# Moving 54 of the attention's exponentials from ScalarE to VectorE in an eight-core layer kernel

## What was changed

In jobs of 14 or 16 groups, and in one half of those of 8, one early group of four blocks has its exponential on VectorE instead of ScalarE, 54 groups in all, each in the part after the ffn. Q is scaled on evacuation so that a score is already in steps of 2^-23 of an octave: clamped and converted to an int32 it has the exponent of the result in its high bits and the fraction in its low ones. Six instructions make the exponential: clamp and convert (it frees the score slot, semaphore vX), mask of the fraction, mask of the exponent, and three steps of a cubic in the fraction, the last of them multiplied by the exponent (semaphore vE). One of the six is put into VectorE's order in each round, ahead of that round's unit and value-sum copies. Joins are put in when a running sum of estimated time (`credit`) is above zero. These groups' value products come last in their job, so the order of the value products is now a queue, and the waits on tAV count by it. The 54 groups write to two buffers of their own.

```diff
+OCTAVE = float(2 ** 23)
+QSCALE = OCTAVE / (32.0 * math.log(2.0))
+CUBIC = (39.94851265, -0.01282617, 0.09567761, 0.01131793)
+MARGIN = -math.log(2.0 / CUBIC[0])
+LOWEST, HIGHEST = -126.0 * OCTAVE, 127.0 * OCTAVE - 64.0
...
+NPD = 2
+X_PLACE = {1: (None, None), 2: (None, None), 3: (None, None), 4: (None, None), 8: (0, None), 14: (1, 1), 16: (1, 1)}
...
-    def score(self, desc, slot):
+    def score(self, desc, slot, on_dve=False):
         p, c, half, blocks, is_first, is_last = desc
         g = len(self.groups)
+        self.on_dve.append(on_dve)
+        self.exp_no.append(sum(1 for x in self.on_dve[:g] if x == on_dve))
+        if on_dve:
+            assert len(blocks) == 4 and not is_last
+            self.held_back.append(g)
+            self.parts_x += [("X", g, i) for i in range(6)]
+        else:
+            if is_first or not self.job_started:
+                self.av_open.add(g)
+                self.job_started = True
+            self.av_queue.append((g, g))
+            if is_last:
+                self.av_queue += [(x, g) for x in self.held_back]
+                self.held_back = []
+                self.av_close.add(self.av_queue[-1][0])
+                self.job_started = False
...
     def values(self, upto, fill=()):
         fill = list(fill)
-        while self.n_av <= min(upto, len(self.groups) - 1):
-            g = self.n_av
-            if self.groups[g][5]:
+        while self.av_queue and self.av_queue[0][1] <= upto:
+            g = self.next_values()
+            if g in self.av_open:
                 for item in fill:
                     self.emit(item)
                 fill = []
             self.pe.append(("AV", g))
-            self.n_av += 1
-            if self.groups[g][6]:
+            if g in self.av_close:
                 p, c, half = self.groups[g][:3]
                 self.dve.append(("A", self.groups[g][4]))
+                self.credit -= 0.45
...
-    def join_some(self, n):
-        if self.job_groups(self.n_av) >= 4:
-            self.dve += self.pending[:n]
-            self.pending = self.pending[n:]
+    def cost(self, item):
+        if item[0] == "join":
+            return (1.25, 0.85, 0.85)[item[2]]
+        return {"gate in": 1.5, "gate": 1.25}[item[0]]
+
+    def join_some(self):
+        ahead = self.av_queue[0][0] if self.av_queue else len(self.groups)
+        if self.pending and self.credit > 0.0 and (self.job_groups(ahead) >= 4 or len(self.pending) > 6):
+            self.credit -= self.cost(self.pending[0])
+            self.dve.append(self.pending.pop(0))
+
+    def exp_piece(self):
+        if self.parts_x:
+            item = self.parts_x.pop(0)
+            self.dve.append(item)
+            self.credit -= (1.25, 0.7, 0.7, 1.25, 1.25, 1.25)[item[2]]
...
         for r in range(n):
-            for d in descs[2 * r:2 * r + 2]:
-                g = self.score(d, self.turn % 3)
-                self.act.append(("E", g))
+            for i in range(2 * r, min(2 * r + 2, len(descs))):
+                d = descs[i]
+                on_dve = place[i] == X_PLACE[size[d[:3]]][d[2]] and len(self.groups) >= self.ngl + 24
+                g = self.score(d, self.turn % 3, on_dve)
+                if not on_dve:
+                    self.act.append(("E", g))
                 if g in self.late:
                     self.act.append(self.late[g])
                 self.turn += 1
+            self.exp_piece()
             want = max(len(todo) * (r + 1) // n, max(due[:r + 1]))
             self.values(len(self.groups) - LAG, todo[done:want])
-            self.join_some(1)
+            self.credit = min(self.credit + 1.65, 1.65)
+            self.join_some()
...
+    XI = at("XI", [128, 1024], I32, 175)
+    XM = at("XM", [128, 1024], I32, 179)
+    XP = at("XP", [128, 1024], F32, 183)
+    PD = [at(f"PD{i}", [128, 1024], BF16, 146.5 + 2 * i) for i in range(NPD)]
...
-        return PBF[g % NPF] if g < P.ngl else PB[(g - P.ngl) % NPB]
+        return (PBF if g < P.ngl else PD if P.on_dve[g] else PB)[P.ring[g]]
...
-                TE.wait_ge(aE, P.before[g] + 1)
+                old = P.before[g]
+                TE.wait_ge(vX if P.on_dve[old] else aE, P.exp_no[old] + 1)
...
-            TE.wait_ge(aE, g + 1)
-            if is_first:
+            TE.wait_ge(vE if P.on_dve[g] else aE, P.exp_no[g] + 1)
+            if g in P.av_open:
                 TE.wait_ge(gWhl, whl_no[p] + 1)
                 if job >= 1:
                     TE.wait_ge(vA, job)
-            opened = not is_first
+            opened = g not in P.av_open
...
-            if NPF <= g < P.ngl:
-                SE.wait_ge(tAV, g - NPF + 1)
-            elif g >= P.ngl + NPB:
-                SE.wait_ge(tAV, g - NPB + 1)
+            if P.prob_prev[g] is not None:
+                SE.wait_ge(tAV, P.av_at[P.prob_prev[g]] + 1)
             SE.activation(out=probs(g)[:, 256 * lo:256 * hi],
                           in_=PS[:, 1024 * P.slot[g] + 256 * lo:1024 * P.slot[g] + 256 * hi],
-                          func=AF.Exp, bias=-MARGIN, scale=1.0 / 32.0).then_inc(aE, 1)
+                          func=AF.Exp, bias=-MARGIN, scale=math.log(2.0) / OCTAVE).then_inc(aE, 1)
...
-                SE.copy(out=q_at(p, c), in_=unit_bank(u)).then_inc(aU, 1)
+                SE.activation(out=q_at(p, c), in_=unit_bank(u), func=AF.Copy, scale=QSCALE).then_inc(aU, 1)
...
-                VE.tensor_copy(out=q_at(p, c), in_=bank).then_inc(vU, 1)
+                VE.tensor_scalar(out=q_at(p, c), in0=bank, scalar1=QSCALE, scalar2=None,
+                                 op0=AOP.mult).then_inc(vU, 1)
...
+        def exp_part(g, part):
+            VE.drain()
+            if part == 0:
+                VE.wait_ge(tS, g + 1)
+                VE.tensor_scalar(out=XI, in0=PS[:, 1024 * P.slot[g]:1024 * P.slot[g] + 1024], scalar1=LOWEST,
+                                 scalar2=HIGHEST, op0=AOP.max, op1=AOP.min).then_inc(vX, 1)
+            elif part == 1:
+                VE.tensor_scalar(out=XM, in0=XI, scalar1=0x7FFFFF, scalar2=0x3E000000,
+                                 op0=AOP.bitwise_and, op1=AOP.bitwise_or)
+            elif part == 2:
+                VE.tensor_scalar(out=XI, in0=XI, scalar1=0x7F800000, scalar2=0x40000000,
+                                 op0=AOP.bitwise_and, op1=AOP.bitwise_xor)
+            elif part == 3:
+                VE.scalar_tensor_tensor(out=XP, in0=XM.bitcast(F32), scalar=CUBIC[1], in1=XM.bitcast(F32),
+                                        op0=AOP.add, op1=AOP.mult)
+            elif part == 4:
+                VE.scalar_tensor_tensor(out=XP, in0=XP, scalar=CUBIC[2], in1=XM.bitcast(F32),
+                                        op0=AOP.add, op1=AOP.mult)
+            else:
+                if P.prob_prev[g] is not None:
+                    VE.wait_ge(tAV, P.av_at[P.prob_prev[g]] + 1)
+                VE.scalar_tensor_tensor(out=probs(g), in0=XP, scalar=CUBIC[3], in1=XI.bitcast(F32),
+                                        op0=AOP.add, op1=AOP.mult).then_inc(vE, 1)
...
-            VE.wait_ge(tAV, P.job_last[job] + 1)
+            VE.wait_ge(tAV, P.job_av[job])
```

More of the change, by code:

```diff
@@ L8 @@
 BF16 = mybir.dt.bfloat16
+I32 = mybir.dt.int32
 AF = mybir.ActivationFunctionType
@@ L20 @@
 EPS = 1e-5
-MARGIN = 3.0
+OCTAVE = float(2 ** 23)
[3 more added lines that the diff above has]
+LOWEST, HIGHEST = -126.0 * OCTAVE, 127.0 * OCTAVE - 64.0
 SKIP_T = 65.0
@@ L104, in __init__ @@
         self.n_av = 0
+        self.on_dve, self.exp_no = [], []
+        self.av_queue, self.av_at, self.av_done = [], {}, 0
+        self.av_open, self.av_close = set(), set()
+        self.held_back, self.pair_av, self.prob_prev = [], {}, {}
+        self.ring, self.job_av = {}, {}
+        self.credit, self.parts_x = 0.0, []
         self.outs, self.pending = [], []
@@ L130, in emit @@
             self.dve.append(("U", item[1]))
+            self.credit -= 0.72
     def step_groups(self, p, c):
@@ L158, in score, with next_values @@
         return g
+    def next_values(self):
+        g = self.av_queue.pop(0)[0]
+        self.av_at[g] = self.av_done
+        self.av_done += 1
+        self.pair_av[self.groups[g][0]] = self.av_done
+        self.job_av[self.groups[g][4]] = self.av_done
+        return g
     def job_groups(self, g):
@@ L206, in rounds @@
         done = 0
+        size, place = {}, {}
+        for i, d in enumerate(descs):
+            place[i] = size.get(d[:3], 0)
+            size[d[:3]] = place[i] + 1
         for r in range(n):
-            for d in descs[2 * r:2 * r + 2]:
-                g = self.score(d, self.turn % 3)
-                self.act.append(("E", g))
+            for i in range(2 * r, min(2 * r + 2, len(descs))):
[4 more added lines that the diff above has]
+                    self.act.append(("E", g))
                 if g in self.late:
@@ L430, in build @@
                 self.pe.append(name)
-                self.n_av += kind == "AV"
+                if kind == "AV":
```

(35 more changed lines are left out.)

## The program it belongs to

```python
# x: (8, 4096, 1024), 16 heads of 64; one x[b] per core
def attn(x, W_kqv):
    k_, q_, v_ = split(x @ W_kqv.T, 3)
    score = einsum('bhsd,bhnd->bhsn', q, k) / sqrt(1024) + slope[h] * (n - s)   # slope 2^(-(h+1)/2)
    return einsum('bhsn,bhnd->bhsd', softmax(score), v)

def ffn(x):      # gf: a small net on the mean over the tokens
    out = x
    for _ in range(3):
        tf = sigmoid(gelu(gelu(gelu(out @ w1 + b1) @ w2 + b2) @ w3 + b3) @ w4 + b4)
        coupling = 0.1 + adaptive_range * (0.7 * gf + 0.3 * tf - 0.5) * 2.0
        out = out + coupling * twist(out)    # twist permutes and negates quarters
    return out

xn = layernorm(x)
x = x + attn(xn) * silu(ffn(xn))
```

## Baseline

| | |
|---|---|
| time, median of 3 | 1478.79 us (1478.63 to 1479.5) |
| span of the profiled execution, slowest core | 1504.0 us; the cores' spans lie between 1470.6 and 1504.0 us |
| busy, whole span | TensorE 1360.3 us (90%), ScalarE 1326.9 us (88%), VectorE 711.7 us (47%), GpSimd 302.7 us (20%) |
| exponentials of the attention's main part | 960 on ScalarE, 844.6 us busy |
| score products, value products | 325.5 us, 285.3 us busy on TensorE |
| chain that ended last | TensorE 69%, ScalarE 14%, waiting for nothing that shows 9% |

### Profiler output for the unedited kernel

How to read it: one execution, slowest core, us unless ns; L and a number is a source line. 1 busy time by engine, 2 the same in 40 slices (tenths; PEclk the granted TensorE clock), 3 DMA queues, 4 the chain that set the end, 5 groups by cost and what they waited for, 6 DMA issues and landing times.

```text
span 1504.0 us, 48421 instructions; the slowest of 8 cores (1470.6 to 1504.0 us)
## 1 busy us (share of the span) xinstructions
PE 1360.3 (90%) x17786; PEld 910.3 (61%) x17786; DVE 711.7 (47%) x1151; ACT 1326.9 (88%) x1970; POOL 302.7 (20%) x496
## 2 busy tenths in 40 slices
PE   4999999999999989699899999999999898988886
PEld 2656788888888866455565555555545555545453
DVE  5772375788888887312212133333233322234444
ACT  3786677889999986599999999999999999999996
POOL 3750053356565756200000000000000000000000
PEclk9887888889999999899999999999999999999998
DMA  8765000312323144221231022334221221113332
GB/s 241 211 131 91 30 1 16 99 58 71 100 62 109 58 134 109 101 76 42 65 65 51 23 72 72 87 95 117 81 65 44 65 65 44 44 44 93 98 87 64
DMA packets 127039, 119.68 MB, mean 80 GB/s; under 512 B 5472, under 2 KB 112224, under 8 KB 126560
## 3 DMA queue, kind: packets, MB, share of 16 engines
q1 hardware_dynamic: 124224, 105.45, 23.7%
q0 software_dynamic: 2592, 11.14, 4.6%
HBM read 92.06 MB, written 35.65 MB: 85 GB/s over the span
## 4 chain that ended last, share of the span: by engine, by line
PE 69%; ACT 14%; issue 9%; POOL 3%; DVE 2%; DMA 1%; DVEq 0%; ACTq 0%; SPq 0%; POOLq 0%
PE PS L1048 19%; PE PS L1064 14%; PE PS L1117 10%; PE PS L1027 10%; ACT PB L1233 10%; PE PS L1075 9%; PE PS L1019 3%; PE PS L1128 2%; PE PS L984 1%; ACT H L1289 1%; ACT H L1299 1%; ACT TY L1353 1%; ACT U L1260 1%; DVE AVS L1463 1%; ACT V L1255 1%
## 5 line engine op out<-in xcount | busy, mean ns | idle before, releaser
L1233 ACT ACTIVATE PB<-PS 128x1024 bf16<-128x1024 f32 (+2 forms) x960 | 844.6, 1126 | 24.4 <-PE PS L1048 24.0
L1048 PE MATMUL PS<-QR,KT 64*128 64x256 bf16 x3392 | 325.5, 273 | 49.4 <-ACT PB L1233 33.9
L1064 PEld LDWEIGHTS PS<-VB,PB 128*128 128x128 bf16 x6784 | 237.2, 97 | 93.5 <-issue 82.3
L1064 PE MATMUL PS<-VB,PB 128*128 128x66 bf16 x6784 | 285.3, 194 | 4.2 <-issue 3.8
L1048 PEld LDWEIGHTS PS<-QR,KT 64*128 64x128 bf16 x3392 | 124.4, 94 | 234.1 <-issue 208.5
L1027 PE MATMUL PS<-XB,WP 128*128 128x512 bf16 (+3 forms) x712 | 202.4, 376 | 12.1 <-DVE QR L1438 7.1
L1117 PE MATMUL PS<-H,W 128*128 128x256 bf16 x1536 | 194.5, 285 | 0.1
L1117 PEld LDWEIGHTS PS<-H,W 128*128 128x128 bf16 x1536 | 155.1, 102 | 24.8 <-issue 0.9
L1463 DVE COPY AVS<-PS 128x264 f32<-128x264 f32 x112 | 48.4, 432 | 241.2 <-PE PS L1064 241.2
L1278 ACT ACTIVATE H<-U,biases_s 128x256 bf16<-128x256 f32 x256 | 113.8, 517 | 6.5 <-DVE U L1576 4.5
L1289 ACT ACTIVATE H<-PS,biases_s 128x256 bf16<-128x256 f32 x192 | 80.6, 474 | 26.5 <-PE PS L1117 26.3
(11 more groups left out here) (139 smaller groups left out, 1738.2 us busy)
## 6 DMA issues: line engine op xcount, KB each, us to landing
XT<-x SPq DMA_DIRECT2D x32, 512.0 KB, 5.5
XF<-x SPq DMA_DIRECT2D x32, 512.0 KB, 4.7
g_s<-Y SPq DMA_DIRECT2D x32, 512.0 KB, 3.8
XJ<-x SPq DMA_DIRECT2D x64, 256.0 KB, 3.4
GJ<-g_s SPq DMA_DIRECT2D x64, 256.0 KB, 4.0
out<-SST SPq DMA_DIRECT2D x64, 256.0 KB, 2.3
WP<-wp POOLq DMA_DIRECT2D x7, 768.0 KB, 9.3
s_s<-SSTF SPq DMA_DIRECT2D x8, 256.0 KB, 5.1
```

What stands on the lines that cost most here:

```text
L1048: i = TE.matmul(PS[:, 1024 * P.slot[g] + 256 * b:1024 * P.slot[g] + 256 * (b + 1)], k_at(p, nt, nt + 1)[hh * 64:(hh + 1) * 64, :], q[hh * ...
L1064: i = TE.matmul(BANK[6][:, (2 * j + hh) * VW:(2 * j + hh + 1) * VW], probs(g)[:, b * 256 + j * 128:b * 256 + (j + 1) * 128], v_at(p, nt, n ...
L1233: SE.activation(out=probs(g)[:, 256 * lo:256 * hi], in_=PS[:, 1024 * P.slot[g] + 256 * lo:1024 * P.slot[g] + 256 * hi], func=AF.Exp, bias= ...
```

## On the chip

The edit cost 3.5% of the run time.

The changed kernel takes 1535.02 us (median of 5 runs, 1530.7 to 1618.31), the kernel before 1479.5 us beside it: a ratio of 1.0351, 95% interval 1.0327 to 1.0374.

A forecast was written before the change was run, and what follows sets the result against it. The prediction took ScalarE as the limit from about 650 us, with TensorE second. Of 50 us off ScalarE it counted 22 + 6 + 5 = 33 us as gain, to 1446 us, range 1432 to 1464.

The forecast's parts named there:

- ScalarE as the limit where the change acts: From about 650 us to the end ScalarE bounds the kernel, busy for 147.4 to 149.2 us of each 150 us.
- 50 us off ScalarE: 54 full exponentials of 0.93 us each leave ScalarE, the limiting engine: 50 us less work there.
- The sizes of the passes and VectorE's idle time: Six VectorE passes take at most 7.4 us a group, 400 us in all; VectorE is busy 230 of 750 us.
- so there is room for it: VectorE, busy for 230 of the 750 us from 700 to 1450 us, can take the passes.
- The first pass alone holds a score slot: Only the first VectorE pass holds a slot, for about one and a third ScalarE groups; ScalarE has two other slots.
- TensorE as a second limit that leaves some 33 of the 50 us: TensorE, same work as before, idle for 66 us of 700 to 1450 us, lets only 33 of 50 us through.
- The 33 us of gain: 22 us from 900 to 1350 us, 6 us from the 250 us before, 5 us from the rest.
- Each of the 54 groups costs a blocked turn of about 1.25 us: VectorE passes ahead of copies block TensorE and ScalarE, eating all 50 us: about 1490 us; slower had chance 0.08.

## Review

### Why the prediction was wrong

The forecast was 33 us faster; it came out 53 us slower (1532.2 us against 1479.5). The main cause is VectorE's passes: at their full length of 1,024 elements they cost 60 us, by standing in its one queue ahead of what TensorE needs (1532.2 us with them, 1471.7 with passes over 128 elements, same order of instructions and waits). The forecast's sum had nothing for this. The relief of ScalarE, in the sum with 33 us, was worth 7. Point by point:

**ScalarE as the limit where the change acts: right.** With the full exponentials of the kernel before cut evenly, each by 64 of its 1,024 elements, and nothing else changed, the kernel took 1442.84 us, 0.9751 of the time before (0.9727 to 0.9775).

**50 us off ScalarE: its saving was somewhat smaller.** Over the attention of core 0 it was busy for 828.7 us before and 792.4 after, 36 us less. A started-again exponential takes 1.02 us where one in an unbroken row takes 0.93, and there were more of the former.

**The sizes of the passes and VectorE's idle time: right; "so there is room for it": wrong.** Four passes took 1,225 ns and two 694, 6.3 us a group under the bound of 7.4; VectorE was busy for 591 of the attention's 898 us. The time was there, and the passes cost 60 us all the same: a sum of idle time says nothing of what waits behind a pass. The Trainium skill, "VectorE: DVE Perf Modes", section "Mode 2×_2P", says that a 32-bit operation with one tensor input, out of SBUF, goes at twice the rate and one with two tensor inputs can't; the 694 ns of the masks and 1,225 ns of the cubic's steps agree.

**"The first pass alone holds a score slot", and no harm from it: right.** Score products waited for that pass 0.6 us in the whole run of the slowest core.

**TensorE as a second limit that leaves some 33 of the 50 us: too strict for an even relief.** The even cut takes 41 us from ScalarE (busy for 787.3 us in the attention of core 0, before 828.7) and brought 37 us. In the four pairs of heads (7, 1, 6 and 0) that hold 32 of the 54 groups TensorE was then busy for 446 of 476 us and ScalarE for 468.

**The 33 us of gain: the step that took a saving in 54 lumps for an even one, and failed.** Relief in a lump is worth little in this pipeline. With the six passes cut to 128 elements, so that they took little of VectorE's time, the kernel took 1471.8 us: 7 us gained. With the same 54 groups' exponentials left on ScalarE and 52 of them cut to 64 elements, and no VectorE pass at all, it took 1469.0: 11 us gained of the 33 that ScalarE was busy less. Its idle time rose by 23 us, and all of that lies before the seven exponentials that follow each short one. In pairs 7, 1, 6 and 0 the short passes took 23 us from ScalarE's busy time (494.1 to 470.9), and its idle time grew from 6 to 24 us; the even cut, with 467.7 us busy, left 8 us idle. The likely mechanism, argued from durations: there are three score slots, and TensorE's rounds of two groups, 1.6 to 1.7 us where it doesn't wait, are only 0.1 to 0.3 us shorter than the 1.87 us of two exponentials. When ScalarE skips one exponential it is at once 0.93 us ahead, and the next scores come no sooner.

**"Each of the 54 groups costs a blocked turn of about 1.25 us", the way to the other side: this happened, and had a chance of 0.08.** It is the main cause of the measured time: the 60 us are 1.1 us a group on average, about the price named. By that price the sum is 54 x 1.25 less 50, 17 us over the time before and 1496 us, where the forecast wrote about 1490; the measured time is higher still, since not 50 but 7 us stood against the 60. That the average comes so near the price is in part luck, as the groups of long and of short jobs cost very different amounts (below). VectorE does its work in order, and TensorE needs it every few us: to empty bank 7, to empty bank 6, and now for the results. The Trainium skill, "TensorE: Matmul & The Clock Gate", section "Architectural detail: the array is 16× 32×32, not 1× 128×128", says that ScalarE's and VectorE's queues are strictly first in, first out; the trace agrees, with evacuations that TensorE waits for standing behind passes (19.0 us in 16 waits in pairs 7, 1, 6, 0, before 1.5 in 2).

- In the jobs of 14 and 16 groups the 46 groups cost 22 us, about 0.5 us each (1493.8 us with only these on VectorE, against 1471.7). Putting each pass behind the copies instead of ahead of them gave at most some 5 us of that, not clear of the noise; then score products waited 6.4 us for the first pass.
- In the jobs of 8 groups the 8 groups cost 38 us, 4.8 us each, which the forecast didn't look at apart. Such a job lasts four rounds of two groups, its value products are wanted about two rounds later, and the result comes after six rounds at one pass a round. TensorE stood 24.0 us in 8 waits for it. Two passes a round removed these waits and gained 16 us; the rest stayed as waits for the value-sum copies and as lower clock.

**Not foreseen: the clock.** The stalls brought TensorE to its lower level of 1.2 GHz more often. In the last two pairs of heads, with the jobs of 8, the mean granted clock was 0.92, before 1.00, and the same products took 131.7 us instead of the 121.9 that they took with the 46 groups alone: 10 of the 32 us by which that stretch grew.

**What the new order costs: nothing.** With the exponentials back on ScalarE, and the scaled Q, the values last and the joins by credit kept, the kernel took 1480.2 us, 1.0013 (0.9999 to 1.0026).

### What to carry to other kernels

A saving on the limiting engine counts only as far as its neighbours can follow at that moment: with a few buffers between two engines of nearly the same pace, spread it over all groups, or expect only a fraction (here 7 us of 40 in lumps, 37 of 41 spread). An engine that is half idle but serves the critical one every few us may have no free time in pieces of 1.2 us (here they cost 60 us); ask what stands behind each piece in its queue. Count rounds from the first piece to the use of the result in the shortest job, not in the typical one.

### What the runs showed of the hardware

A stall of 1.7 us can bring the lower clock and a second loss. Core 0 of the changed kernel, windows of 1 to 3 us (us; busy us and instructions of PE, PEld, DVE, ACT, POOL; granted clock; DMA share; GB/s): TensorE idle in the first, then at 1.2 GHz for about 3 us, then back at 2.4:

```profile
981.00:982.00 1.00, 0.00 (x0) 0.01 (x1) 0.84 (x2) 0.94 (x2) 0.00 (x0) 1.00 0.81 235
982.00:985.00 3.00, 2.97 (x27) 1.57 (x28) 2.22 (x3) 1.36 (x2) 0.00 (x0) 0.53 0.48 143
985.00:986.00 1.00, 1.00 (x9) 0.31 (x8) 0.00 (x0) 0.58 (x1) 0.00 (x0) 0.71 0.66 201
986.00:987.00 1.00, 1.00 (x24) 0.61 (x18) 0.00 (x0) 0.51 (x1) 0.00 (x0) 1.00 0.87 250
```

With two passes a round in the jobs of 8, TensorE on core 0 stood 2.0 to 2.2 us for a value-sum copy eight times, once for each of the 8 groups, and each time the clock fell within 2 us of the end of the wait. One of the eight, idle in the first window and slow in the second:

```profile
1341.00:1343.00 2.00, 0.00 (x0) 0.00 (x0) 1.88 (x3) 0.91 (x1) 0.00 (x0) 1.00 0.10 25
...
1344.00:1347.00 3.00, 3.00 (x29) 1.54 (x28) 2.70 (x4) 2.80 (x3) 0.00 (x0) 0.51 0.00 0
```

Not every stall does it: after one of 2.16 us in the changed kernel, at 1406.8 us, the granted clock stayed 1.00. The Trainium skill, "TensorE: Matmul & The Clock Gate", section "What's actually happening", names the two levels and says that the throttled one is the default which activity lifts; the fall after an idle stretch agrees. No run separated the clock from the stalls, so its 10 us are read from busy times only.
